# Coupled-neuron integration on 8 cores: the first path from cells of 8 steps, and x's rows by indirect DMA

## What was changed

The matrix of weights and its matmuls go. The host lays x out again as a table whose row n is x's row n and row n + 1 (512 rows of 2 KB, 1 KB for each of the two); four indirect DMAs of GpSimd fetch for each neuron the row at its place, 1 MB in all, and VectorE adds both parts to the drive. The windows go too. A coarse march of two steps of 1.28 gives a first guess for all time; four rounds then work on all 256 steps at once, as 32 cells of 8 steps (tiles of 128x128). TensorE means the drive over each cell, and afterwards fills the cells to steps with small scaled identities (bridge and shares for q, fill_p for p). The sweep keeps its form; in its correction the change is sampled at four points of a cell rather than two, a quadratic term (bent) is added, and the bounds for another sweep are wider. force, lean and next force of the first block follow once q and p are whole. Stay-warm matmuls between guesses are gone. The core of the diff:

```diff
-W = 64
-WINDOWS = T // W
-GUESSES = 3
+L = 8
+K = T // L
+KB = K // NB
+ROUNDS_ON_PATH = 4
+MARCH = 2
+SPAN = T // MARCH
+PER_SPAN = K // MARCH
 SETS = 2
...
-SWEEP_BOUND = 1e-2
-ROUND_BOUND = 2.5e-3
+SWEEP_BOUND = 4e-2
+ROUND_BOUND = 2e-2
...
+            sp.dma_start(small_t[:], small).then_inc(small_loaded, 16)
+            for b, cs in sets:
+                sp.dma_start(x_t[:, cs], x[:, cs]).then_inc(x_loaded[b], 16)
             sp.dma_start(eye[:], identity).then_inc(eye_loaded, 16)
-            sp.dma_start(coup[:], coupling).then_inc(coup_loaded, 16)
-            sp.dma_start(x_t[:, :, steps(1)], x[:, :, steps(1)]).then_inc(x_loaded[1], 16)
+            for b, cs in sets:
+                sp.dma_start(coup[:, cs], coupling[:, cs]).then_inc(coup_loaded[b], 16)
             sp.sem_inc(y_stored, 16 * SETS)
...
+            act.wait_ge(biased, 1)
+            for b, cs in sets:
+                act.wait_ge(x_loaded[b], 16)
+                for c in range(cs.start, cs.stop):
+                    for i in range(MARCH):
+                        span = slice(i * SPAN, (i + 1) * SPAN)
+                        a.activation(drive[:, c, span], x_t[:, c, span], ACT.Identity, bias=bias_t[:, c:c + 1],
+                                     accum_out=own_sum[:, c, i:i + 1]).then_inc(own_ready, 1)
...
+            def coup_in_brief(b):
+                act.wait_ge(coup_loaded[b], 16)
+                a.activation(coup_brief[:, sets[b][1]], coup[:, sets[b][1]], ACT.Copy).then_inc(brief_ready, 1)
+            for r in range(ROUNDS_ON_PATH):
+                act.wait_ge(pair_ready, r + 1)
+                a.activation(tanh_pair[:], pair[:, :, 1:], ACT.Tanh, scale=0.5).then_inc(tanh_pair_ready, 1)
+                if r:
+                    act.wait_ge(bend_ready, r)
+                a.activation(squared[:], pair[:, :, 1:], ACT.Square, scale=float(np.sqrt(STEP / 24.0))).then_inc(squared_ready, 1)
+                act.wait_ge(squared_ready, r + 1)
+                a.activation(half_growing[:], squared[:], ACT.Exp, scale=-3.0, bias=half_cell_step[:, 0:1]).then_inc(half_growing_ready, 1)
+                a.activation(growing[:, :, 1:], squared[:], ACT.Exp, scale=-6.0, bias=cell_step_size[:, 0:1]).then_inc(growing_ready, 1)
+                if r == 0:
+                    for b, cs in sets:
+                        coup_in_brief(b)
+                    act.wait_ge(cells_driven, NC)
+                    a.activation(twice_lean[:], of_lean, ACT.Copy).then_inc(lean_ready_w, 1)
+                    a.activation(by_half(less_sum), halves(of_drive), ACT.Copy, scale=-L * DT).then_inc(less_sum_ready, 1)
+                if r == ROUNDS_ON_PATH - 1:
+                    act.wait_ge(p_sum_ready, r + 1)
+                    a.activation(p_high[:], p_sum[:], ACT.Copy).then_inc(p_high_ready, 1)
+            for h in range(NB):
+                act.wait_ge(p_fill_ready, h + 1)
+                a.activation(p[:, :, steps(h)], p_filled[h][:], ACT.Copy, scale=P_FELT).then_inc(p_set, 1)
...
+            def drive_of_cells(c):
+                pe.wait_ge(drive_half_ready, c + 1)
+                for j in range(L):
+                    t.matmul(of_drive[:, c], eighth_eye[:], drive_half[:, c, eighths(j)], start=c == j == 0, stop=False)
+                for j in range(L):
+                    m = t.matmul(of_lean[:, c], lean_eye[j][:], drive_half[:, c, eighths(j)], start=False, stop=c == NC - 1 and j == L - 1)
+                m.then_inc(cells_driven, 1)
+            def bridge(h, runs):
+                to = filled[h][:].rearrange("p c (k j) -> p c k j", j=L)
+                rows = in_cells(drive_half, h)
+                if runs[0] == 0:
+                    t.matmul(filled[h][:], nought[:], drive_half[:, :, steps(h)], start=True, stop=False)
+                for i in runs:
+                    t.matmul(to[:, :, :, i + 1:], step_eye[:], held(rows[:, :, :, i:i + 1], NC, KB, L - 1 - i), start=False, stop=False)
...
+            for c in range(NC - 1):
+                drive_of_cells(c)
+            pe.wait_ge(p_eye_ready, 1)
+            for r in range(ROUNDS_ON_PATH):
+                into = sums_w[r % 2]
+                if r:
+                    pe.wait_ge(cell_drive_ready, 1)
+                    t.matmul(into, eye[:], cell_drive[:], start=True, stop=False)
+                pe.wait_ge(tanh_pair_ready, r + 1)
                 for c in range(NC):
+                    for j in range(NC):
+                        if r == 0 and c == 0 and j % 2 == 0:
+                            pe.wait_ge(brief_ready, j // 2 + 1)
+                        t.matmul(into[:, c], coup_brief[:, j, P * c:P * (c + 1)], tanh_pair[:, j], start=r == c == j == 0, stop=False)
+                pe.wait_ge(p_sum_ready, r + 1)
+                t.matmul(into, p_eye[:], p_sum[:, :, :K], start=False, stop=False)
+                t.matmul(into, p_eye[:], p_sum[:, :, 1:], start=False, stop=True).then_inc(sums_w_ready, 1)
+                if r == 0:
+                    drive_of_cells(NC - 1)
+                    pe.wait_ge(fill_eyes_ready, 1)
+                    bridge(0, range(L - 1))
+                elif r == 1:
+                    pe.wait_ge(less_sum_ready, 1)
+                    shares(filled[0], part_eye, less_sum[:, 0], False)
+                    bridge(1, range(2))
+                elif r == 2:
+                    bridge(1, range(2, L - 1))
+                    shares(filled[1], part_eye, less_sum[:, 1], False)
                 else:
+                    pe.wait_ge(p_high_ready, 1)
+                    pe.wait_ge(p_low_ready, 1)
+                    pe.wait_ge(p_part_cut, 1)
+                    pe.wait_ge(p_bump_ready, 1)
+                    pe.wait_ge(share_eyes_ready, 1)
+                    fill_p(0)
+            pe.wait_ge(q_part_ready, 1)
+            for h in range(NB):
+                shares(filled[h], part_eye, q_part[:, h], True).then_inc(fill_ready, 1)
+            fill_p(1)
+            for b in range(SETS):
+                pe.wait_ge(coup_loaded[b], 16)
+            pe.wait_ge(p_set, NB)
             pe.wait_ge(consts_set, 2)
...
+            def gather(c):
+                g.indirect_dma_start(out=near_rows[:, c], out_offset=None, in_=table,
+                                     in_offset=bass.IndirectOffsetOnAxis(ap=row[:, c:c + 1], axis=0)).then_inc(gathered[c], 16)
+            pool.wait_ge(row_ready, 1)
+            for c in range(NC):
+                gather(c)
...
+            dve.wait_ge(small_loaded, 16)
+            v.tensor_scalar(place[:], start, 1.0, 0.5 * (N - 1), ALU.add, ALU.mult).then_inc(place_ready, 1)
+            v.tensor_scalar(bias_t[:], bias_in, SHIFT, None, ALU.subtract).then_inc(biased, 1)
             dve.wait_ge(place_ready, 1)
+            v.tensor_scalar(near_row[:], place[:], 0.0, float(N - 1), ALU.max, ALU.min).then_inc(place_ready, 1)
             v.tensor_scalar(place[:], place[:], 0.0, float(N - 1), ALU.max, ALU.min).then_inc(place_ready, 1)
+            dve.wait_ge(place_ready, 3)
+            v.tensor_tensor(beyond[:], near_row[:], place[:], ALU.is_gt).then_inc(place_ready, 1)
+            dve.wait_ge(place_ready, 4)
+            v.tensor_tensor(row[:], near_row[:], beyond[:], ALU.subtract).then_inc(row_ready, 1)
+            dve.wait_ge(row_ready, 1)
+            v.tensor_tensor(upper[:], place[:], row[:], ALU.subtract).then_inc(upper_ready, 1)
+            dve.wait_ge(upper_ready, 1)
...
+            dve.wait_ge(own_ready, NC * MARCH)
+            for i in range(MARCH):
+                v.scalar_tensor_tensor(push[:, :, i], own_sum[:, :, i], 1.0 / SPAN, p_start[:], ALU.mult, ALU.subtract).then_inc(push_ready, 1)
+            for i in range(MARCH):
+                here = at[:, :, i]
+                dve.wait_ge(at_ready, 2 * i + 1)
+                v.scalar_tensor_tensor(pull[:], here, -MARCH_STEP / 3.0, here, ALU.mult, ALU.mult).then_inc(pull_ready, 1)
...
+            dve.wait_ge(at_ready, 2 * MARCH + 1)
+            v.tensor_tensor(legs[:], at[:, :, 1:], at[:, :, :MARCH], ALU.subtract).then_inc(legs_ready, 1)
...
+            m.then_inc(pair_ready, 1)
...
+            for c in range(NC):
+                dve.wait_ge(gathered[c], 16)
+                dve.wait_ge(lower_ready, 1)
+                dve.wait_ge(own_ready, MARCH * (c + 1))
+                axpy(drive[:, c], near_rows[:, c, :T], lower[:, c:c + 1], drive[:, c]).then_inc(drive_ready, 1)
+                dve.wait_ge(drive_ready, 2 * c + 1)
+                axpy(drive[:, c], near_rows[:, c, T:], upper[:, c:c + 1], drive[:, c]).then_inc(drive_ready, 1)
+                dve.wait_ge(drive_ready, 2 * c + 2)
+                v.tensor_scalar(drive_half[:, c], drive[:, c], -DRIVE_FAR, DRIVE_FAR, ALU.max, ALU.min).then_inc(drive_half_ready, 1)
+            for r in range(ROUNDS_ON_PATH):
+                if r:
+                    dve.wait_ge(path_made, r)
+                    v.tensor_tensor(plain[:], path[:, :, :K], path[:, :, 1:], ALU.add).then_inc(plain_ready, 1)
```

(196 more changed lines are left out.)

280 lines of the change are left out of this document (83 added, 197 removed).

## What the kernel has to compute

```python
def rk4(q, p, drive):   # four stages, DT = 0.01, clip to +-20; each stage needs
    dq = q - q**3/3 - p + drive + tanh(q) @ coupling.T + bias
    dp = 0.08 * (q + 0.7 - 0.8 * p)
ix = (cond + 1) * 0.5 * 511                       # (8, 512)
x = x + w0 * x[.., i0] + w1 * x[.., i0 + 1]       # x (8, 256 steps, 512 neurons), i0 = floor(ix)
q_trace = scan(rk4, (cond, cond), drive = x)      # 256 steps one after another
return x + q_trace
```

## Where the time went without the edit

| | us |
|---|---|
| measured, median of 3 runs (range) | 112.1 (111.79 to 113.19) |
| profiled execution, span on its slowest core | 110.2 |
| spans of the 8 cores | 105.5 to 110.2 |
| TensorE busy, matmuls | 79.9 (72%) |
| VectorE busy | 91.7 (83%) |
| ScalarE busy | 43.8 (40%) |
| GpSimd busy | 4.7 (4%) |

### One profiled run, no edit

The page is one execution under the profiler, slowest core; times in us unless marked ns, Lnnn a source line. Parts: engine busy times, 40 slices in busy tenths (PEclk is TensorE's granted clock), DMA queues, the critical chain, the costliest instruction groups (busy, mean ns, idle before and its releaser), DMA issues.

```text
span 110.2 us, 2002 instructions; the slowest of 8 cores (105.5 to 110.2 us)
## 1 busy us (share of the span) xinstructions
PE 79.9 (72%) x678; PEld 70.4 (64%) x678; DVE 91.7 (83%) x250; ACT 43.8 (40%) x119; POOL 4.7 (4%) x31
## 2 busy tenths in 40 slices
PE   6920999666098907764479999999999999922470
PEld 6910999544096705744369889899898999821220
DVE  0008976998969999999999999999999999999451
ACT  5005580685356335736487524062842100072000
POOL 8000800000000000000000000000000000000000
PEclk9997559999959999999999999999999999985555
DMA  0168400000000000000000000000000000000022
GB/s 6 77 170 293 144 1 0 6 3 0 0 0 0 0 3 6 0 3 0 0 0 6 0 0 0 0 6 0 0 0 3 0 6 0 0 0 0 0 94 97
DMA packets 2217, 2.55 MB, mean 23 GB/s; under 512 B 544, under 2 KB 1696, under 8 KB 2080
## 3 DMA queue, kind: packets, MB, share of 16 engines
q1 hardware_dynamic: 2208, 2.43, 6.7%
HBM read 1.91 MB, written 0.52 MB: 22 GB/s over the span
## 4 chain that ended last, share of the span: by engine, by line
DVE 42%; issue 7%; PE 3%; ACT 2%; DVEq 0%
DVE p_end L524 4%; DVE cubic L739 4%; DVE mean L524 3%; DVE force L524 3%; DVE point L524 2%; DVE change L802 2%; PE sums L484 2%; DVE path_w L660 1%; DVE y L828 1%; DVE miss L798 1%; DVE q_end L524 1%; DVE y L841 1%; DVE lean L524 1%; DVE mean L727 1%; DVE point L775 1%
## 5 line engine op out<-in xcount | busy, mean ns | idle before, releaser
L449 PEld LDWEIGHTS sums<-tanh_q,coup 128*128 128x128 f32 x256 | 29.6, 192 | 3.8 <-issue 2.9
L449 PE MATMUL sums<-tanh_q,coup 128*128 128x128 f32 x256 | 29.8, 275 | 0.7 <-ACT tanh_q L330 0.7
L411 PE MATMUL sums<-tanh_w,coup_half 128*128 128x64 f16 x144 | 6.1, 198 | 14.5 <-ACT tanh_w L295 14.5
L411 PEld LDWEIGHTS sums<-tanh_w,coup_half 128*128 128x128 f16 x144 | 5.3, 101 | 17.6 <-issue 17.4
L379 PE MATMUL unread<-ones 128*128 128x128 f32 x106 | 15.4, 307 | 1.1 <-POOL ones L502 1.1
L379 PEld LDWEIGHTS unread<-ones 128*128 128x128 f32 x106 | 15.0, 221 | 1.4 <-POOL ones L502 1.1
L295 ACT ACTIVATE tanh_w<-pair_w 128x128 f16<-128x128 f32 x18 | 4.6, 302 | 15.9 <-DVE pair_w L616 14.7
L388 PE MATMUL mixed<-x_t,weight 128*128 128x128 f32 x32 | 6.3, 385 | 5.0 <-DVE weight L543 5.0
L330 ACT ACTIVATE tanh_q<-point 128x512 f32<-128x512 f32 x6 | 3.8, 630 | 14.9 <-DVE point L524 9.9
L388 PEld LDWEIGHTS mixed<-x_t,weight 128*128 128x128 f32 x32 | 6.1, 298 | 5.2 <-issue 5.2
L528 DVE TENSOR_SCALAR place<-place 128x512 f32<-128x512 f32 x1 | 0.4, 427 | 8.5 <-DMA neuron<-neuron_of 8.5
(11 more groups left out here) (145 smaller groups left out, 141.9 us busy)
## 6 DMA issues: line engine op xcount, KB each, us to landing
coup<-coupling SPq DMA_DIRECT2D x1, 1024.0 KB, 9.7
x_t<-x SPq DMA_DIRECT2D x2, 256.0 KB, 8.9
out<-y SPq DMA_DIRECT2D x2, 256.0 KB, 2.0
place<-cond SPq DMA_DIRECT2D x1, 256.0 KB, 6.4
eye<-identity SPq DMA_DIRECT2D x1, 64.0 KB, 7.7
neuron<-neuron_of SPq DMA_DIRECT2D x1, 2.0 KB, 7.3
start<-cond_of SPq DMA_DIRECT2D x1, 2.0 KB, 6.0
bias_t<-bias SPq DMA_DIRECT2D x1, 2.0 KB, 7.6
```

What stands on the lines that cost most here:

```text
L411: m = t.matmul(into[:, c], coup_half[:, j, P * c:P * (c + 1)], tanh_w[:, j], start=False, stop=n == 0 and c == j == NC - 1)
L449: m = t.matmul(into[:, c], coup[:, j, P * c:P * (c + 1)], tanh_q[:, h, j], start=c == j == 0, stop=k == STAGES - 1 and c == j == NC - 1)
```

## Forecast, written ahead of the run

Before the sweep it saw a chain of engines taking turns, in the sweep TensorE full and VectorE nearly so. 112.1 - 25.3 (earlier first point) + 0.3 (small tiles) + 1 (clock, gathers) = 88.1; predicted 88 us, range 83.5 to 95.

## On the chip

New time over old: 1.411, so slower.

| | before | after |
|---|---|---|
| measured, median (range) | 112.29 (111.79 to 113.19), 4 runs | 157.99 (156.82 to 160.03), 4 runs |
| ratio, 95% interval | | 1.411 (1.384 to 1.438) |
| profiled span, slowest core | 110.2 | 155.5 |
| spans of the other seven cores | 105.5 to 109.5 | 91.1 to 94.2 |
| TensorE / VectorE / ScalarE busy, slowest core | 79.9 / 91.7 / 43.8 | 113.6 / 124.1 / 48.2 |

What follows compares the result with a forecast made beforehand.

Steps and rivals of the forecast that it cites:

- The step that failed: Sweep and tail: the change leaves them alone but for a few small tiles, 47.9 us of the 110.2.
- The rival: A second sweep if the coarser path leaves a change over the bound: some 50 us more, 138 us; slower 0.05.
- First round over at about 17: Before the sweep: coup and last gathered rows at about 12, then two coup_brief copies and the cells' drive, ending near 17.
- Rounds of 3.0 to 3.5 us each: Rounds on the path: three after the first take 9 to 10 us, so the path is whole at about 27.
- First tanh_q 4 us after the path, first point 5.97 after it: Between path and sweep: clip, filling and copies take some 4 us; first point at about 37 instead of 62.27, saving 25.3.
- Sweep and tail unchanged, 47.9 us plus 0.3: From the first point on: today's 47.9 us stays, and added small tiles give back 0.3 us.
- 1 us for a lower clock and the gathers: Allowance of 1 us: less matmul work before the sweep may hold the granted clock at 0.5, plus the gathers.
- the last gathered rows: At the start: 2.6 MB land in some 9 us at 293 GB/s, so coup and these rows come at about 12.

## Review

### Why the prediction was wrong

**The main cause.** Core 1 runs the sweep a second time. After four rounds of guessing its path has not settled, the test on the sweep's change (bound 4e-2) asks for another turn, and the loop repeats: 63.1 us on that core from one test of the loop to the next, and the kernel ends with its slowest core. With the number of sweeps limited to one the kernel took 97.35 us, and with a bound of 6e-2 it took 97.18. With the bound left at 4e-2, a fifth round on the path made it 102.69, and a first guess from four coarse steps in place of two, before the same four rounds, 101.24 (one run); the changed kernel takes 157.99, the kernel before 112.29 (111.84 beside these runs).

**The step that failed.** The forecast of 88 us let each core sweep once, as before. It named a second sweep as the way to the other side, but gave it a chance of only 0.05 and no reason for the figure. The time of a loop with a test on data isn't a number of the trace of another path: the trace of before showed that its own path passes a bound of 1e-2, and nothing on how far a coarser one is from 4e-2. Eight cores with eight sets of data have to pass, and one that doesn't sets the time. The widened bounds in the diff were a sign that the new path is worse. With five rounds and the bound on the sweep's change put back to 1e-2 all eight cores sweep twice (172.26 us).

**The rival's price was too low as well.** It was said to be some 50 us, for a total of 138; a turn of the loop took 63.1. From the first point of the sweep to the test it is 46.6 us, close to the 47.9 us of today's sweep and tail on which the price rested. Left out was what stands between two sweeps: 9.8 us from the test to the next tanh_q on core 1, the renewal of q and p, with VectorE alone on tiles of 128x1024 and TensorE idle; and most of the 6.8 us from there to the first point. In the idle stretch the granted clock falls to its lower level, 1.2 GHz: it is 0.50 from 94 to 103 us and 1.00 from 103.5. The first 32 matmuls take 5.18 us; the next 32 take 3.73:

```profile
100.48 5.18 PE L521 MATMUL sums<-tanh_q,coup 128*128 128x128 f32 x32 [11.38 <-ACT tanh_q L374]
...
106.35 3.73 PE L521 MATMUL sums<-tanh_q,coup 128*128 128x128 f32 x32
```

**What the change saves with one sweep: 15 us, not 24.** With the sweeps limited to one, the profiled execution took 95.91 us (the median of four is 97.35), and core 3 (the slowest, 94.0 us) shows where the rest of the forecast went. Its timeline, from the end of ScalarE's sums of x to the first point, and two windows (length, busy us of PE, PEld, DVE, ACT and POOL, granted clock, DMA share, GB/s):

```profile
9.89 0.24 DVE L644 SCALAR_TENSOR_TENSOR push<-own_sum,p_start 128x4 f32<-128x4 f32 x2 [5.81 <-ACT drive L319]
...
13.82 0.48 DVE L618 SCALAR_TENSOR_TENSOR drive<-near_rows,lower,drive 128x256 f32<-128x256 f32 x1
...
15.30 0.64 PE L426 MATMUL sums<-drive_half,eighth_eye 128*128 128x32 f16 x8 [9.26 <-DVE drive_half L682]
...
18.62 0.87 DVE L682 TENSOR_SCALAR drive_half<-drive 128x256 f16<-128x256 f32 x1
...
21.46 0.27 ACT L347 ACTIVATE less_sum<-sums 128x128 f16<-128x128 f32 x1
21.88 0.29 DVE L618 SCALAR_TENSOR_TENSOR part<-sums,known_part 128x128 f32<-128x128 f32 x1 [1.15 <-ACT less_sum L347]
22.20 0.29 DVE L718 TENSOR_TENSOR gain<-half_growing,part 128x128 f32<-128x128 f32 x1
22.70 0.43 DVE L721 TENSOR_TENSOR_SCAN path<-growing,gain 128x132 f32<-128x132 f32 x1 [0.20 <-DVE gain L718]
...
26.10 0.43 DVE L721 TENSOR_TENSOR_SCAN path<-growing,gain 128x132 f32<-128x132 f32 x1
29.45 0.43 DVE L721 TENSOR_TENSOR_SCAN path<-growing,gain 128x132 f32<-128x132 f32 x1
32.89 0.43 DVE L721 TENSOR_TENSOR_SCAN path<-growing,gain 128x132 f32<-128x132 f32 x1
...
37.79 0.63 ACT L374 ACTIVATE tanh_q<-q 128x512 f32<-128x512 f32 x1 [0.70 <-ACTq L365]
...
38.56 5.46 PE L521 MATMUL sums<-tanh_q,coup 128*128 128x128 f32 x32 [2.29 <-ACT tanh_q L374]
...
44.91 0.69 DVE L835 SCALAR_TENSOR_TENSOR point<-sums,lift 128x512 f32<-128x512 f32 x1 [2.69 <-PE sums L528]
```

```profile
14.00:23.00 9.00, 7.51 (x92) 6.14 (x92) 6.39 (x16) 2.64 (x6) 5.46 (x10) 0.51 0.01 2
...
34.00:45.00 11.00, 8.71 (x52) 7.35 (x53) 6.37 (x11) 5.55 (x12) 0.00 (x0) 0.84 0.01 2
```

- *First round over at about 17: it was 23.1.* This is the largest error. The forecast counted the loads, the copies of coup and the drive of the cells, and not what VectorE does before that in a row. The march, the first guess, its p_sum and bend fill 9.89 to 13.90; four times two additions and a cut to half precision, some 1.4 us each, last to 19.49; then TensorE at the lower clock (0.51 in the first window), ScalarE's two copies and VectorE's last three steps follow.
- *Rounds of 3.0 to 3.5 us each: right,* 3.35 to 3.44 (22.70, 26.10, 29.45, 32.89). The path was whole at 33.3, not 27.
- *First tanh_q 4 us after the path, first point 5.97 after it: nearly.* The tanh_q came at 37.8, 4.5 later, and the point 7.1 after that, since the granted clock was 0.84 in the second window and the first 32 matmuls took 5.46 us, against 3.84 in the kernel before. On cores 1, 5 and 6 of the same execution they took 3.83 or 3.84.
- *Sweep and tail unchanged, 47.9 us plus 0.3:* 94.0 - 44.9 = 49.1, less than 1 us more.
- *1 us for a lower clock and the gathers: too little.* Nothing waited for the gathers (below), and the lower clock cost more than that: beside the 1.6 us on the first 32 matmuls of the sweep, nearly the whole first window stands at it (0.51).

So the point stood at 44.9, not 37, and the tail was 49.1, not 48.2. That is 8.8 us, for which the forecast had set 1 us aside: it explains the 7.8 us from 88.1 to the 95.91 of this execution, and has nothing to do with the second sweep.

**The gathers did not set the pace.** The forecast had the last gathered rows among what the first round waits for. On core 1 of the changed kernel GpSimd issues the four of them at 3.92 to 7.78 and the additions of the gathered rows begin at 12.22, right behind bend, with no wait before any of the eight, and on the other seven cores it is the same:

```profile
12.01 0.29 DVE L672 SCALAR_TENSOR_TENSOR bend<-squared,pair 128x128 f32<-128x128 f32 x1
...
12.22 0.48 DVE L618 SCALAR_TENSOR_TENSOR drive<-near_rows,lower,drive 128x256 f32<-128x256 f32 x1
...
13.33 0.43 DVE L682 TENSOR_SCALAR drive_half<-drive 128x256 f16<-128x256 f32 x1
...
7.78 0.95 POOL L579 DMA_INDIRECT near_rows<-table,row  x1 [0.27 <-issue]
```

Their rows on GpSimd are 0.95 to 1.16 us long, while the profile's page gives 5.7 us from issue to landing. By the Trainium skill, Perfetto Trace Analysis, DMA Instruction — SWDGE (GPSIMD), such a row ends when the descriptors are made and not when the data are there; the two numbers agree with that. What fills the stretch is additions with two tensors. The Trainium skill, VectorE: DVE Perf Modes, Mode 2×_2P, says that an operation on one tensor in SBUF can use both read ports and one on two tensors can't; the kernel before agrees, with 0.43 us for a tensor_scalar of 128x512 and 0.68 us for a scalar_tensor_tensor of the same size.

### What to carry to other kernels

Where a loop ends by a test on data, predict the number of turns before the time of one: ask what in the trace or the code bounds the distance to the bound, and price another turn with everything between two turns in it. Time on many cores is that of the worst data, so look at the spans of all cores first; seven early cores and one late by a whole turn were a question of convergence here. Where an iteration is cut, the cheap turns guard the dear one. Here the fifth round costs 5.3 us of the kernel's time (102.69 against 97.35 with one sweep), and leaving it out costs 55.3 (157.99 against 102.69), ten times as much. The 5.3 us are more than the 3.35 of a round: with nothing to fill between the last two rounds TensorE stood idle for 2.02 us, and the granted clock was 0.50 in the last round and most of the filling behind it.

### What was not expected of the hardware

The stretch between two sweeps cost more than VectorE's work in it: 1.60 us pass between the test's result and the first renewal, with semaphores cleared and a register loaded (91.78, against the test's row at 90.03 with 0.15 us). And TensorE's half clock reached further than in the kernel before: on core 0 of the changed kernel the granted clock was 0.50 from 12 to 22 us where TensorE was idle until 14.9 us and busy for 6.82 us of the stretch; it was 0.97 from 22 to 37 us. In the kernel before it was 0.79 from 12 to 22 us (core 2).
